# Expert rows added into the output by a scattering DMA, and GpSimd's low parts in four pieces

**Profiler page.** One profiled execution on the slowest core, in us unless ns is written; L12 is line 12 of the kernel. 1 busy time (PEld: TensorE's weight loads), 2 busy tenths in 40 slices (PEclk: granted clock), 3 DMA queues, 4 the chain that ended last, 5 costly groups with the idle time before them and its releaser, 6 DMA issues.

```text
span 1189.8 us, 31376 instructions
## 1 busy us (share of the span) xinstructions
PE 924.5 (78%) x10696; PEld 794.1 (67%) x10697; DVE 753.8 (63%) x2408; ACT 472.2 (40%) x932; POOL 451.9 (38%) x648
## 2 busy tenths in 40 slices
PE   0687588778799985888898888898378899899960
PEld 0676577667688874767777777777267777667750
DVE  5447577676766663678787878787734444444434
ACT  0123244434433332455555555554334444444430
POOL 4923232333333335344555555545501111212125
PEclk9788555555555555555555555555579899999985
DMA  7554202121100000000000000000311101111015
GB/s 189 160 147 121 68 19 63 40 80 40 40 0 0 0 1 1 2 7 13 8 13 8 13 8 13 9 12 11 81 26 36 33 23 37 31 33 33 29 39 181
DMA packets 31457, 49.55 MB, mean 42 GB/s; under 512 B 5983, under 2 KB 23863, under 8 KB 31386
## 3 DMA queue, kind: packets, MB, share of 16 engines
q1 hardware_dynamic: 24208, 37.05, 11.1%
q0 software_dynamic: 5376, 8.03, 2.2%
q10 hardware_dynamic: 1834, 3.95, 1.2%
HBM read 36.90 MB, written 11.63 MB: 41 GB/s over the span
## 4 chain that ended last, share of the span: by engine, by line
issue 43%; POOL 20%; PE 15%; DVE 11%; DMA 6%; ACT 2%; POOLq 1%; SPq 1%; DVEq 0%; ACTq 0%
POOL p_lo L610 7%; PE ps_q L1308 5%; PE ps_q L1237 3%; POOL results L680 3%; DMA pixT<-in_pixT 3%; POOL routed L668 3%; DVE mpad L1074 2%; DMA got<-results 1%; PE ps_o L1316 1%; PE ps_a L1352 1%; PE ps_v L1323 1%; POOL rstd_s L643 1%; POOL stream L652 1%; DMA w_center<-in_w_center 1%; DVE w_scaled L867 1%
## 5 line engine op out<-in xcount | busy, mean ns | idle before, releaser
L610 POOL TENSOR_TENSOR p_lo<-probs,p_hi 81x972 f16<-81x972 f32 x64 | 137.3, 2146 | 185.1 <-ACT probs L764 183.9
L1308 PE MATMUL ps_q<-aT,w_qk 96*128 96x81 f16 x2304 | 169.4, 271 | 40.4 <-DVE aT L1017 26.5
L1308 PEld LDWEIGHTS ps_q<-aT,w_qk 96*128 96x128 f16 x2304 | 158.2, 145 | 53.1 <-DVE aT L1017 30.6
L1423 PE MATMUL ps_s<-xs,w 97*128 97x128 f16 (+1 forms) x1728 | 160.6, 236 | 28.0 <-issue 17.8
L1423 PEld LDWEIGHTS ps_s<-xs,w 97*128 (+1 forms) x1728 | 127.0, 102 | 63.4 <-issue 38.0
L1197 DVE TENSOR_TENSOR hs<-h,hs 128x384 f16<-128x384 f32 x96 | 53.0, 553 | 126.6 <-ACT hs L825 126.6
L1367 PE MATMUL ps_q<-values,p_hi 81*81 81x33 f16 x768 | 110.2, 224 | 14.2 <-DVE k_low L1060 11.2
L1367 PEld LDWEIGHTS ps_q<-values,p_hi 81*81 81x81 f16 x768 | 104.3, 172 | 23.0 <-issue 16.8
L1369 PE MATMUL ps_q<-values,p_lo 81*81 81x17 f16 x768 | 108.3, 212 | 0.0
L1369 PEld LDWEIGHTS ps_q<-values,p_lo 81*81 81x81 f16 x768 | 103.2, 175 | 0.0
L679 POOL TENSOR_TENSOR tick<-minus_one,eps 1x1 f32<-1x1 f32 x48 | 8.6, 180 | 213.9 <-ACT ys L833 213.8
(11 more groups left out here) (227 smaller groups left out, 2048.6 us busy)
## 6 DMA issues: line engine op xcount, KB each, us to landing
w_whole<-in_e SPq DMA_DIRECT2D x16, 576.0 KB
pix<-in_pix SPq DMA_DIRECT2D x16, 367.5 KB
pixT<-in_pixT SPq DMA_DIRECT2D x16, 367.5 KB, 4.6
picked<-routed SPq DMA_DIRECT2D x48, 97.0 KB, 1.9
got<-results SPq DMA_DIRECT2D x8, 486.0 KB
w_center<-in_w_center SPq DMA_DIRECT2D x5, 576.0 KB, 11.7
out<-stream SPq DMA_DIRECT2D x4, 486.0 KB
w_qk<-in_qk ACTq DMA_DIRECT2D x2, 576.0 KB
```

The lines of the kernel that those rows point to most:

```text
L610: tt(p_lo[:, p], probs[:, :, :, :], p_hi[:, p], ALU.subtract).then_inc(p_lo_ready, 1)
L1308: last = pe.matmul(ps_q[:, (a * GROUPS + g) * SEQ:(a * GROUPS + g + 1) * SEQ], w_qk16[:, block, w, c, a, g, :], aT[:, p, x, c, :], start=( ...
L1423: last = pe.matmul(ps_s[:, 2 * p + half, m * TILE:(m + 1) * TILE], w1[0:k, bass.ds(first + at, 128)], xs[0:k, p, x, c, :], start=(i == 0), ...
```

**Old kernel.**

- median of 3 runs: 1192.42 us
- profiled execution: 1191.65 us, its span 1189.8 us
- TensorE busy: 924.5 us (78%)
- VectorE busy: 753.8 us (63%)
- ScalarE busy: 472.2 us (40%)
- GpSimd busy: 451.9 us (38%)
- low part on GpSimd (L610): 64 instructions, 137.3 us
- 180 to 445 us (block 0): TensorE busy 223.7 us, granted clock 0.53 to 0.55
- 520 to 830 us (block 1): TensorE busy 268.2 us, granted clock 0.53
- 885 to 1150 us (experts): TensorE busy 240.7 us, granted clock 0.94
- 1155 to 1189.8 us: TensorE idle, VectorE busy 13.5 us, GpSimd 16.6 us, DMA 172 GB/s

**Reference program.**

```python
h = tokenizer(x); h = concatenate([h, txt], axis=1)         # 32 x 81 x 192
h = h + attention(layernorm(h))                             # block 0, 12 heads
h = h + ffn(layernorm(h))                                   # block 1

def ffn(x):
    x = x + attention(layernorm(x, g1, b1))                 # softmax over 81 keys
    t = layernorm(x, g2, b2).reshape(-1, 192)               # 2592 tokens
    top_val, top_idx = top_k(t @ gate_w.T + gate_b, 2)
    score = softmax(top_val)
    for e in range(8):                                      # cw: scores of the chosen experts, else 0
        out += cw[:, e] * (gelu(t @ w1[e].T + b1[e]) @ w2[e].T + b2[e])
    return x + out
```

**Patch.**

`out` gets 128 more rows for the padding. As soon as eight more images have their residual rows, they are stored in `out`. The scatter of a tile goes to `out` with an addition in the DMA, at row `token` for both choices; padding rows go to the 128 rows behind the tokens. Each scatter waits until the one before has landed. `results`, `got` and the pass over them are gone. The low part is four subtractions of 81 x 243 in the place of one of 81 x 972, with one signal after the fourth.

```diff
 # SyncE
+            sp.wait_ge(route_in, 16 * ROUTE_LOADS)
+            sp.dma_start(t["out"][TOKENS:TOKENS + TILE, :], padding[:, 0:DIM]).then_inc(out_done, 16)
+            for c in range(IMAGES // COMBINE):
+                sp.wait_ge(res_done, (c + 1) * COMBINE)
+                sp.dma_start(t["out"][c * COMBINE * SEQ:(c + 1) * COMBINE * SEQ].rearrange("(b s) d -> s b d", s=SEQ),
+                             stream[:, c * COMBINE:(c + 1) * COMBINE, :]).then_inc(out_done, 16)
...
             tiles(sp, fetch, row_i, (EXPERTS * REGION,))
-            for u in range(SLOTS):
-                sp.wait_ge(ys_out[u], 16 * TILES // SLOTS)
-            for c in range(IMAGES // COMBINE):
-                if c >= 2:
-                    sp.wait_ge(summed_dve, c - 1)
-                    sp.wait_ge(summed_pool, c - 1)
-                for k in range(TOP):
-                    sp.dma_start(got[:, c % 2, k], t["results"][k * TOKENS:(k + 1) * TOKENS, :]
-                                 .rearrange("(b s) d -> s b d", s=SEQ)[:, c * COMBINE:(c + 1) * COMBINE, :])\
-                        .then_inc(got_in[c % 2], 16)
-            for c in range(IMAGES // COMBINE):
-                sp.wait_ge(summed_dve, c + 1)
-                sp.wait_ge(summed_pool, c + 1)
-                sp.dma_start(t["out"][c * COMBINE:(c + 1) * COMBINE].rearrange("b s d -> s b d"),
-                             stream[:, c * COMBINE:(c + 1) * COMBINE, :]).then_inc(out_done, 16)
-            sp.wait_ge(out_done, 16 * (IMAGES // COMBINE))
+            sp.wait_ge(out_done, 16 * (IMAGES // COMBINE + 1))
 # GpSimd
                 pool.wait_ge(p_ready, i + block * IMAGES + 1)
-                tt(p_lo[:, p], probs[:, :, :, :], p_hi[:, p], ALU.subtract).then_inc(p_lo_ready, 1)
+                for r in range(ROWS):
+                    last = tt(p_lo[:, p, r], probs[:, r], p_hi[:, p, r], ALU.subtract)
+                last.then_inc(p_lo_ready, 1)
...
                 pool.wait_ge(ys_ready, j + 1)
                 pool.wait_ge(ticked, j + 1)
+                if known is None or known >= 1:
+                    pool.wait_ge(ys_out[(u - 1) % SLOTS], (quad if u == 0 else quad + 1) * 16)
                 tt(tick[:, :], minus_one[0:1, :], eps[0:1, :], ALU.mult).then_inc(ticked, 1)
                 nc.gpsimd.indirect_dma_start(
-                    out=t["results"],
+                    out=t["out"],
                     out_offset=bass.IndirectOffsetOnAxis(ap=picked[:, u, DIM + 1:DIM + 2].bitcast(U32), axis=0),
-                    in_=ys[:, u, :], in_offset=None, bounds_check=TOP * TOKENS - 1, oob_is_err=False)\
+                    in_=ys[:, u, :], in_offset=None, compute_op=ALU.add)\
                     .then_inc(ys_out[u], 16)
+            pool.wait_ge(out_done, 16 * (IMAGES // COMBINE + 1))
             tiles(pool, send)
-            combine(pool, nc.gpsimd, slice(DVE_SHARE, COMBINE), summing_pool, summed_pool)
+            for u in range(SLOTS):
+                pool.wait_ge(ys_out[u], 16 * TILES // SLOTS)
 # VectorE
-            combine(dve, nc.vector, slice(0, DVE_SHARE), summing_dve, summed_dve)
 # inputs
-    arrays["dest"] = np.arange(SEQ, dtype=f)[:, None] + np.arange(TOP, dtype=f) * TOKENS
+    arrays["dest"] = np.arange(SEQ, dtype=f)[:, None] + np.zeros(TOP, f)
-    pad.view(np.uint32)[:, DIM + 1] = NOWHERE
+    pad.view(np.uint32)[:, DIM + 1] = TOKENS + np.arange(TILE)
```

More of the change, by code:

```diff
@@ L49 @@
 ROW = DIM + 2
-NOWHERE = 1 << 20
 LOGIT_AT, RANK_AT, MAX_AT = 200, 216, 224
@@ L73 @@
 COMBINE = 8
-DVE_SHARE = 6
 def build(nc, t):
@@ L232, in build @@
         ys = sb("ys", [TILE, SLOTS, DIM])
-        got = sb("got", [SEQ, 2, TOP, COMBINE, DIM])
         ps_s = ctx.enter_context(nc.psum_tensor("ps_s", [128, ROWS, 512], F32))
@@ L351, in build @@
         ys_out = [sem(f"ys_out{u}") for u in range(SLOTS)]
[L352 to L356, removed]
         out_done = sem("out_done")
@@ L413, in lag_of @@
             return (3, 5)[block]
-        def combine(eng, engine, share, summing, summed):
-            eng.wait_ge(res_done, IMAGES)
-            for c in range(IMAGES // COMBINE):
[L419 to L423, removed]
         by_tile = stream[0:PATCHES].rearrange("s (k i) d -> s k i d", i=2)
@@ L479, in _ @@
                 load_expert(e)
+            sp.wait_ge(route_in, 16 * ROUTE_LOADS)
[4 more added lines that the diff above has]
+                             stream[:, c * COMBINE:(c + 1) * COMBINE, :]).then_inc(out_done, 16)
             sp.wait_ge(tables, 1)
-            sp.wait_ge(route_in, 16 * ROUTE_LOADS)
             counts = nc.values_load_multi_w_load_instructions(
@@ L1560 @@
                for name, a in arrays.items()}
-    tensors["out"] = nc.dram_tensor("out", (IMAGES, SEQ, DIM), F32, kind="ExternalOutput").ap()
+    tensors["out"] = nc.dram_tensor("out", (TOKENS + TILE, DIM), F32, kind="ExternalOutput").ap()
     tensors["routed"] = nc.dram_tensor("routed", (EXPERTS * REGION + TILE, ROW), F32, kind="Internal").ap()
-    tensors["results"] = nc.dram_tensor("results", (TOP * TOKENS, DIM), F32, kind="Internal").ap()
     build(nc, tensors)
     r = _run(nc, [{"in_" + name: a for name, a in arrays.items()}], core_ids=[0])
-    return r.results[0]["out"]
+    return r.results[0]["out"][0:TOKENS].reshape(IMAGES, SEQ, DIM)
```

**Effect.** New time over old: 0.9681, so faster.

| | before | after |
|---|---|---|
| median | 1192.14 us (4 runs, 1189.94 to 1194.05) | 1154.96 us (4 runs, 1153.67 to 1155.66) |
| ratio, 95% interval | | 0.9681, 0.9665 to 0.9696 |
| profiled execution, its span | 1191.65, 1189.8 us | 1155.36, 1153.5 us |

What follows compares the result with a forecast made beforehand. Two limits were taken: the pass over the results at the end, and in block 1 the low part holding VectorE. The sum was 1192.4 - 30 - 5 = 1157 us, range 1145 to 1171.

Steps and rivals of the forecast that it cites:

- the end: After the last scatter: load, add and store of results, 34.4 us with TensorE idle, would go; about -30 us.
- the low part: Block 1: four pieces let VectorE get in between; 0.15 us saved an image, times 32, about -5 us.
- That the chain of waits hides: Scatters: about 3 us a tile hides under 5.7 us spacing; only the last two tiles feel it.
- The way to the slow side: Adding scatter lands in 7 us, each tile takes 7.6 us, 91 us more, near 1249 us; chance of slower 0.10.
- that the end comes about 1 us after the last landing: Kernel's end: last adding scatter lands near 1159 us, span ends about 1160.
- each next small operation on VectorE may meet the next piece: Block 1: VectorE's small operations may each meet another piece, so only 0.15 us an image was taken.
- TensorE's wait of 0.22 us in one step: Block 1: with the mask operation held 1.98 us, TensorE waits for what VectorE makes later in the step.

**Why the prediction was right, and which of its terms were mis-sized.**

The time fell close to the forecast, 1154.96 us for 1157, and that is in part luck: the end was forecast 4 us too good and the low part 6.5 us too poor, and the two errors have opposite signs. The mechanism of each term was right, the removed pass and VectorE let in between the pieces; two steps inside them were not.

**The main cause.** The pass over the results is gone. Before, 36.5 us of the span lay behind the start of the last scatter, in which results were loaded, added and stored; after, 8.1 us. With the adding scatter and the early stores alone and the low part whole, the kernel takes 1166.49 us, 25.9 us less than before, of 37.2 us in all. This term was forecast as 30 us.

**That the chain of waits hides.** It was argued that an adding scatter lands in 3 to 3.5 us and the tiles are 5.7 us apart, so that only the last scatter waits. This held: 3.5 us at the median, and only the last scatter shows a wait for a landing. The average hides how close it was: a whole link of the chain is 4.25 us, the shortest distance between two earlier scatters 4.4 us. With plain scatters, taking the chain away left the expert stage at 269 us and moved only the last scatter, from 2.6 to 1.2 us behind its rows. The way to the slow side, a landing of 7 us, didn't come. An adding scatter also keeps GpSimd for 1.55 us instead of 0.99, in a stage where GpSimd waits for the rows of 46 of the 48 tiles from ScalarE, 174.9 us in all. The Trainium skill, "DMA: Bandwidth & Descriptors", section "Rules for kernel authors", says that an accumulating DMA reads its destination and writes it later with nothing holding the bytes in between, and asks for a wait for the earlier DMA; no run here took the wait from adding scatters, so none shows the loss.

**The step that failed in this term: that the end comes about 1 us after the last landing.** It came 4.6 us after it, where the kernel before ended about 1 us after the transfers of its last store. With GpSimd's last wait moved to SyncE the span ended 2.4 us after the landing, and 4.4 us after GpSimd's last work. In all six kernels that end with a scatter the span ended 4.4 to 5.0 us after GpSimd's last instruction; what is done in that time no trace shows. Before, it lay under the last stores (GpSimd's last addition ended at 1184.0, the span at 1189.8 us); the change made GpSimd the engine that ends last and laid it bare. By the profile that is 3.6 us of the 4 us by which the term was too large.

**The low part in pieces: right way, less than half the size.** 5 us were forecast; with the low part whole in the changed kernel it costs 11.5 us. The step of block 1 fell from 11.90 to 11.36 us, 0.54 us where 0.15 was taken. The step of the argument that failed is that each next small operation on VectorE may meet the next piece and so use up the gain. Four operations of the routing (cast, mask, hits, placed) can be held; in nearly every step three of them are, for 0.6 to 0.7 us each, and those behind them run unheld beside the last piece. The length of a hold isn't what counts: with two pieces the hold was halved to 1.0 us, and the step was 11.78 us, a fifth of the gain. What counts is that all held operations are through before the last piece begins. Where four were held in the changed kernel the next step came after 11.81 us, and where the cast was held through all four pieces after 12.41 us.

The saving goes one to one into the step since the low part lies in a loop between GpSimd and VectorE: low part, VectorE's first product behind the routing, its mean and variance of an image's rows, GpSimd's work on these and its scatters, next low part. The first leg fell from 3.28 to 2.80 us (means of 20 steps), the rest stayed at 8.6 us. The prediction looked at TensorE's wait of 0.22 us in one step, which is not what sets it. In block 0, where the low parts were cut as well, nothing was gained (332.1 us before, 332.3 after): there each low part waits for ScalarE. The Trainium skill, "SBUF — State Buffer", section "SBUF: two separate sides", says that GpSimd and VectorE have one port pair in common, that whoever starts first has it for the whole instruction, and that of VectorE's operations those with two inputs in SBUF or in a two-port mode need it. By that page the mask, with two inputs in SBUF, should be held to the end of one whole low part, and the trace agrees: 1.98 us where it takes 0.17.

**What the pieces cost** is 27 us more of GpSimd (164.7 us for 137.3), or 0.14 us for each of the three more starts of a low part, as was taken. It fits into time in which GpSimd waited: in block 0 for ScalarE before each low part (5 us each), in block 1 for VectorE's mean and variance behind each (4.85 us before in one step, 3.98 after). Between 520 and 830 us TensorE waited for a low part once, 2.0 us, and its wait for the operation behind VectorE's first product fell from 9.8 to 4.9 us.

**Not settled.** Alone on the kernel before, the pieces gave 14 us by the medians and 8 us by the profiled execution, with runs spread over 9 us; in that execution 3.9 us were lost ahead of block 1, and block 1 with the way to the first scatter was 11.0 us shorter. The expert stage differs by up to 2.7 us from kernel to kernel with no pattern that the runs show. Why the cast was sometimes held through all four pieces, as twice in block 1 of the changed kernel, isn't shown; each of these steps took about 1 us longer than those around it.

**What to carry to other kernels.**

A reduction that runs alone at the end can go into the scatter that precedes it, when the time between any two scatters, and not only the average, is above one whole link of the chain (here at least 4.4 us against 4.25); then the chain costs at its last link only. Where GpSimd holds VectorE with one long instruction, count the VectorE operations that it holds and cut it into enough pieces that all of them are through before the last piece: halves gave a fifth of what quarters gave. This pays where the hold lies in the loop that sets the step, as in block 1, and not where the low part waits for another engine, as in block 0. And look at which engine ends last: if it is GpSimd, its own end counts.

**What the runs showed of the hardware that was not expected.**

- The span ended 4.4 to 5.0 us after GpSimd's last scatter or last wait in all six kernels that end with a scatter, whether the scatter added or not and whoever waited for its landing. In the kernel whose last wait is SyncE's this is counted from the end of the issue of the last scatter.
- An adding scatter of 128 rows of 768 bytes took 1.55 us on GpSimd and landed after 3.5 us (3.3 to 3.6), a plain one that drops rows of padding 0.99 and 2.3 us (2.1 to 3.4).
- Beside a running GpSimd subtraction of 81 x 243, three of VectorE's small operations that read one tile (adding 1 to 81 x 1 values, summing 81 x 16 to 81 x 2, a reciprocal of 81 x 1) took 0.14 to 0.17 us, while cast, mask and hits took 0.56 to 0.64 us, and the cast reads one tile too.
- A held operation mostly got in at the end of one GpSimd instruction, but not always: twice in block 1 of the changed kernel the cast was held through all four pieces, for 2.54 and 2.65 us.
